# Layer 1 projections of a two-layer block: one sequence at a time, rewritten over two sequences at a time

## What was changed

The hardware loop becomes nine unrolled turns; in turn b TensorE, VectorE and ScalarE work on sequence b and finish sequence b - 1. The taps of q are multiplied into the weights once, and q is made by four matmuls that add to one bank, each reading the input shifted by one token more. The taps of k and v read PSUM directly, without a copy; the first tap covers all tokens and each later one starts a token further on. TensorE reads the input where it lies (GpSimd's copy goes). The gate beta of all 8 sequences is made ahead of the first turn, with one sigmoid. The products go tile by tile with the heads innermost, so consecutive ones use different groups of 32 rows. Buffers that are stored get a second copy, with semaphores of their own. Of the diff only the lines that come in are shown, with their surroundings; those that go are in the listing above.

```diff
+        k_ps, v_ps, q_ps = ps[0:3]
+        tok_ps = {"q": ps[3], "k": ps[4], "v": ps[5]}
+        turn_ps = [ps[6], ps[7], ps[5]]
+        m_ps = [ps[0], ps[1], ps[2], ps[6]]
+        beta_ps, short_ps = ps[7], ps[7]
...
+        beta = sb("beta", [P, B, NB * HL])
         ss, rt, rn = (sb(n, [P, 2, NB * HL]) for n in ("ss", "rt", "rn"))
...
+        qn = sb("qn", [P, NB, P])
+        kn, kb, vb = ([sb(f"{n}{i}", [P, NB, P]) for i in range(2)] for n in ("kn", "kb", "vb"))
+        nT = [[sb(f"nT{i}{j}", [P, S]) for j in range(3)] for i in range(2)]
+        m = [sb(f"m{i}", [P, HL, NB, P]) for i in range(2)]
...
+            def project(b):
+                after(pe, m_ready, b - 1)
+                for bank, name, i in ((k_ps, "k", 1), (v_ps, "v", 2)):
+                    nc.tensor.matmul(bank[:, :], w[:, i * P:(i + 1) * P], st["hsT"][:, seq(b)], start=True, stop=True)\
+                        .then_inc(proj_done[name], 1)
+                if b == 0:
+                    pe.wait_ge(wq_ready, 1)
+                for sh in range(KC):
+                    last = nc.tensor.matmul(q_ps[:, sh:S], wq[:, KC - 1 - sh, :], st["hsT"][:, b * S:(b + 1) * S - sh],
+                                            start=sh == 0, stop=sh == KC - 1, skip_group_check=True)
+                last.then_inc(proj_done["q"], 1)
+
+            def turn_normed(b):
+                pe.wait_ge(norm_ready, b + 1)
+                pe.wait_ge(kept, b + 1)
+                for i, src in enumerate((qn, kn[b % 2], kb[b % 2])):
+                    for t in range(NB):
+                        last = nc.tensor.transpose(turn_ps[i][:, tile(t)], src[:, t, :], st["ident"][:, :])
+                last.then_inc(nT_done, 1)
+
+            def turn_raw(b):
+                for name in ("k", "q", "v"):
+                    pe.wait_ge(silu_ready[name], b + 1)
+                    if name == "v":
+                        after(pe, nT_ready, b)
+                    for t in range(NB):
+                        last = nc.tensor.transpose(tok_ps[name][:, tile(t)], chan[name][:, tile(t)], st["ident"][:, :])
+                    if name == "q":
+                        last.then_inc(pair_done, 1)
+                last.then_inc(tok_done, 1)
+
+            def products(b):
+                pe.wait_ge(nT_ready, b + 1)
                 for t in range(NB):
...
+                    for h in range(HL):
+                        hh = slice(h * CH, (h + 1) * CH)
+                        last = nc.tensor.matmul(m_ps[h][:, tile(t)], nT[b % 2][2][hh, tile(t)], nT[b % 2][1][hh, tile(t)],
+                                                start=True, stop=True)
+                        if t == NB - 1:
+                            last.then_inc(m_done, 1)
+
+            def turn_short(b):
                 pe.wait_ge(short_ready, b + 1)
...
                 for t in range(NB):
...
+                    last = nc.tensor.transpose(short_ps[:, tile(t)], shT[:, tile(t)], st["ident"][:, :])
                 last.then_inc(sh_done, 1)
...
+            for n in range(NT):
+                last = nc.tensor.matmul(beta_ps[:, n * HL:(n + 1) * HL], st["hsT"][:, tile(n)],
+                                        w[:, 3 * P:3 * P + HL], start=True, stop=True)
+            last.then_inc(beta_done, 1)
+            for b in range(B + 1):
+                if b < B:
+                    project(b)
+                if b:
+                    turn_normed(b - 1)
+                if b < B:
+                    turn_raw(b)
+                if b:
+                    products(b - 1)
+                if b < B:
+                    if b == 0:
+                        pe.wait_ge(beta_ready, 1)
+                    turn_short(b)
...
+            for j in range(KC):
+                last = nc.vector.tensor_tensor(wq[:, j, :], w[:, 0:P], taps[:, j, :], ALU.mult)
+            last.then_inc(wq_ready, 1)
+            heads = lambda ap: ap.rearrange("p (g e) -> p g e", e=CH)
+            flat = lambda ap: ap.rearrange("p t (h e) -> p (t h) e", e=CH)
+
+            def convolve(b, name, bank, i):
+                v.wait_ge(proj_done[name], b + 1)
+                v.wait_ge(silu_ready[name], b)
+                step(nc.vector.tensor_scalar(conv[name][:, :], bank[:, :], cw[:, i, KC - 1:KC], None, ALU.mult))
+                for sh in range(1, KC):
+                    op = nc.vector.scalar_tensor_tensor(out=conv[name][:, sh:], in0=bank[:, 0:S - sh],
+                                                        scalar=cw[:, i, KC - 1 - sh:KC - sh], in1=conv[name][:, sh:],
+                                                        op0=ALU.mult, op1=ALU.add)
+                    if sh < KC - 1:
+                        step(op)
+                    else:
+                        op.then_inc(conv_ready[name], 1)
...
+            def masked(b):
+                if b >= 2:
+                    v.wait_ge(m_stored[b % 2], 16 * n_m * (b // 2))
+                for h in range(HL):
+                    v.wait_ge(m_done, b * HL + h + 1)
+                    last = nc.vector.tensor_tensor(m[b % 2][:, h, :, :], m_ps[h][:, :].rearrange("p (t j) -> p t j", j=P),
+                                                   bc(mask[:, :], NB), ALU.mult)
+                last.then_inc(m_ready, 1)
+
+            def normalise(b):
                 v.wait_ge(rt_ready, b + 1)
                 step(nc.vector.reciprocal(rn[:, :, :], rt[:, :, :]))
...
+                v.wait_ge(tok_done, b + 1)
+                after(v, nT_done, b)
+                if b >= 2:
+                    v.wait_ge(tok_stored[b % 2], 48 * (b // 2))
+                z = b % 2
+                betas = bc(beta[:, b, :], CH, 2)
+                nc.vector.tensor_tensor(flat(qn[:, :, :]), heads(tok_ps["q"][:, :]), bc(rn[:, 0, :], CH, 2), ALU.mult)
+                step(nc.vector.tensor_tensor(flat(kn[z][:, :, :]), heads(tok_ps["k"][:, :]), bc(rn[:, 1, :], CH, 2), ALU.mult))
+                nc.vector.tensor_tensor(flat(vb[z][:, :, :]), heads(tok_ps["v"][:, :]), betas, ALU.mult)
+                nc.vector.tensor_tensor(flat(kb[z][:, :, :]), flat(kn[z][:, :, :]), betas, ALU.mult).then_inc(norm_ready, 1)
+
+            for b in range(B + 1):
+                step.restart()
+                if b < B:
+                    convolve(b, "k", k_ps, 1)
+                    convolve(b, "v", v_ps, 2)
+                    shorten(b)
+                    if b == 0:
+                        v.wait_ge(beta_ready, 1)
+                        step(nc.vector.tensor_scalar(beta[:, :, :], beta[:, :, :], 1e-6, None, ALU.max))
+                    squares(b)
+                if b:
+                    masked(b - 1)
+                if b < B:
+                    normalise(b)
...
+            a.wait_ge(beta_done, 1)
+            nc.scalar.activation(beta[:, :, :], beta_ps[:, 0:NT * HL].rearrange("p (b g) -> p b g", b=B), ACT.Sigmoid)\
+                .then_inc(beta_ready, 1)
+            a.wait_ge(zero, 1)
+
+            def activate(b, name, src):
+                a.wait_ge(conv_ready[name] if name != "q" else proj_done["q"], b + 1)
+                after(a, tok_done, b)
+                if name == "v":
+                    after(a, short_ready, b)
+                nc.scalar.activation(chan[name][:, :], src[:, :], ACT.Silu).then_inc(silu_ready[name], 1)
+
+            def copy_turned(b):
+                z = b % 2
+                a.wait_ge(nT_done, b + 1)
+                if b >= 2:
+                    a.wait_ge(m_done, (b - 1) * HL)
+                    a.wait_ge(chan_stored[z], 32 * (b // 2))
                 for i in range(3):
...
+                    last = nc.scalar.copy(nT[z][i][:, :], turn_ps[i][:, :])
+                last.then_inc(nT_ready, 1)
...
+            def roots(b):
+                a.wait_ge(pair_done, b + 1)
+                after(a, ss_ready, b)
+                after(a, norm_ready, b)
+                for i, name in enumerate(("q", "k")):
+                    last = nc.scalar.activation(sq[:, i, :], tok_ps[name][:, :], ACT.Square)
+                last.then_inc(sq_ready, 1)
                 a.wait_ge(tok_done, b + 1)
...
+                nc.scalar.copy(st["vd"][:, b * (NB + 1) + 1:(b + 1) * (NB + 1), :], tiles(tok_ps["v"][:, :]))
                 a.wait_ge(ss_ready, b + 1)
                 nc.scalar.activation(rt[:, :, :], ss[:, :, :], ACT.Sqrt).then_inc(rt_ready, 1)
...
+
+            def keep(b):
                 a.wait_ge(sh_done, b + 1)
...
+                nc.scalar.copy(st["short"][:, b * NB:(b + 1) * NB, :], tiles(short_ps[:, :])).then_inc(kept, 1)
+
+            for b in range(B + 1):
+                if b < B:
+                    activate(b, "k", conv["k"])
+                    activate(b, "q", q_ps)
+                    activate(b, "v", conv["v"])
+                if b:
+                    copy_turned(b - 1)
+                if b < B:
+                    roots(b)
+                    keep(b)
...
+    a["cwq"] = l("q_cw").T.reshape(1, KC, P)
```

(138 more changed lines are left out.)

## The program it belongs to

```python
def _short_conv(x, w):                       # w: 4 taps a channel, causal
    xp = jnp.pad(x, ((0, 0), (K - 1, 0), (0, 0)))
    return _silu(sum((xp[:, j:j + L, :] * w[:, j] for j in range(K))))
q_in = _short_conv(hidden_states @ q_w.T, q_cw)
k_in = _short_conv(hidden_states @ k_w.T, k_cw)
v_in = _short_conv(hidden_states @ v_w.T, v_cw)
beta = jnp.maximum(jax.nn.sigmoid(hidden_states @ b_w.T), 1e-06)
local_short = _fir_conv(v_direct, fir_short_w)   # 5 causal taps
q, k = _l2norm(q), _l2norm(k)                # by head
v, kb = v * beta, k * beta
M = jnp.where(strict_lower, kb @ k.T, 0.0)   # by head and chunk of 32 tokens
...
```

## Where the time went without the edit

| what | value |
|---|---|
| time, median of 3 runs | 4223.95 us (4221.42 to 4224.21) |
| the profiled execution's own time | 4226.62 us |
| its span in the trace | 4224.9 us |
| TensorE (PE) busy over the span | 2747.4 us, 65% |
| VectorE (DVE) busy | 1918.7 us, 45% |
| ScalarE (ACT) busy | 1367.1 us, 32% |
| mean granted TensorE clock | 0.764 of full speed |
| the stage of the change, first projection to last mask | 2231.9 us to about 2507 us of the span |

### Profiler output for the unedited kernel

One profiled execution on the slowest core, in us unless ns is written; L12 is line 12 of the kernel. 1 busy time (PEld: TensorE's weight loads), 2 busy tenths in 40 slices (PEclk: granted clock), 3 DMA queues, 4 the chain that ended last, 5 costly groups with the idle time before them and its releaser, 6 DMA issues. The chain is left out here.

```text
span 4224.9 us, 46524 instructions
## 1 busy us (share of the span) xinstructions
PE 2747.4 (65%) x16137; PEld 1745.2 (41%) x16137; DVE 1918.7 (45%) x3619; ACT 1367.1 (32%) x2816; POOL 724.5 (17%) x956
## 2 busy tenths in 40 slices
PE   2368879999999626999944559898344310555552
PEld 1134435555555323444433338788222210444441
DVE  3378766666666443333335558122555561111113
ACT  2246645555555422333343320000333220111111
POOL 1222115555555200000000000000100005111110
PEclk7679989999999858999955555667566555777776
DMA  1121100000000020000021123310000301222222
GB/s 57 53 54 36 42 26 3 4 4 4 4 4 1 19 66 19 13 14 5 0 63 39 48 73 101 84 45 15 4 0 0 90 0 61 66 70 70 70 70 83
DMA packets 186183, 156.25 MB, mean 37 GB/s; under 512 B 54426, under 2 KB 166797, under 8 KB 185565
## 3 DMA queue, kind: packets, MB, share of 16 engines
q1 hardware_dynamic: 177242, 142.53, 12.0%
q0 software_dynamic: 4544, 9.35, 0.7%
q10 hardware_dynamic: 4224, 2.10, 0.2%
HBM read 111.86 MB, written 47.22 MB: 38 GB/s over the span
## 5 line engine op out<-in xcount | busy, mean ns | idle before, releaser
L2447 DVE TENSOR_TENSOR f_act<-f_silu,f_gu 128x256 f32<-128x256 f32 x156 | 65.7, 421 | 568.6 <-ACT f_silu L2426 568.4
L1276 DVE TENSOR_TENSOR x_hg<-x_h,x_g_ps 128x512 f32<-128x512 f32 x248 | 170.7, 688 | 329.6 <-PE x_y_ps L1221 296.8
L938 ACT ACTIVATE a_p<-a_s_ps,a_nmax 128x512 f32<-128x512 f32 (+3 forms) x512 | 268.1, 542 | 129.1 <-DVE a_nmax L854 129.1
L854 DVE TENSOR_REDUCE a_nmax<-a_s_ps 128x2 f32<-128x1024 f32 (+3 forms) x256 | 205.1, 822 | 170.0 <-PE a_s_ps L755 166.5
L1261 ACT ACTIVATE x_h<-x_h_ps,x_w 128x512 f32<-128x512 f32 x256 | 175.8, 687 | 324.1 <-PE x_g_ps L1217 296.2
L1213 PE MATMUL x_h_ps<-x_anT,x_w 128*128 128x512 f32 x512 | 263.6, 598 | 25.3 <-DMA x_gT<-gT_d 24.7
L912 POOL TENSOR_SCALAR a_p<-a_p,a_rden 128x512 f32<-128x512 f32 (+3 forms) x512 | 263.9, 536 | 12.1 <-DVE a_rden L861 11.9
L2377 PE MATMUL f_x<-ident,f_xr 128*128 128x128 f32 x78 | 26.3, 443 | 350.5 <-DMA f_xr<-sorted_d 350.5
L1221 PE MATMUL x_y_ps<-x_hg,x_w 128*128 128x512 f32 x496 | 253.1, 592 | 0.0
L554 DVE TENSOR_REDUCE a_shift<-a_s_ps 128x2 f32<-128x1024 f32 (+3 forms) x256 | 202.1, 820 | 53.9 <-PE a_s_ps L461 51.8
L2426 ACT ACTIVATE f_silu<-f_gu 128x256 f32<-128x256 f32 x156 | 59.9, 384 | 487.7 <-PE f_gu L2389 485.2
(11 more groups left out here) (433 smaller groups left out, 5901.6 us busy)
## 6 DMA issues: line engine op xcount, KB each, us to landing
f_w<-in_wgud SPq DMA_DIRECT2D x39, 768.0 KB
l_band<-in_fir_long SPq DMA_DIRECT2D x16, 768.0 KB
parts_d<-p_parts SPq DMA_DIRECT2D x16, 384.0 KB, 2.5
a_qs<-parts_d SPq DMA_DIRECT2D x96, 64.0 KB
a_ks<-parts_d SPq DMA_DIRECT2D x96, 64.0 KB
sorted_d<-in_fill SPq DMA_DIRECT2D x1, 5031.0 KB
f_xr<-sorted_d SPq DMA_DIRECT2D x39, 129.0 KB
x_w<-in_w SPq DMA_DIRECT2D x8, 514.0 KB
```

The costliest lines, as they stand in the source:

```text
L854: last = nc.vector.tensor_reduce(nmax[g % 4][:, 2 * at:2 * at + 2], s_ps[g % 2][:, :, c:c + width(i)], AX.X, ALU.max, negate=True)
L938: last = nc.scalar.activation(p[g % 4][:, h, c:c + width(i)], s_ps[g % 2][:, h, c:c + width(i)], ACT.Exp, bias=nmax[g % 4][:, col], accum_ ...
L1276: nc.vector.tensor_tensor(hg[q][:, :], h[q][:, :], g_ps[q][:, :], ALU.mult).then_inc(hg_ready, 1)
```

## A guess before measuring

The chain through one sequence was taken as the bound; with two overlapped, seven turns of 22.5 us, 18 for the first, 8 for beta, 11 for the last half make 195 us against 275 us: 4145 us, range 4112 to 4175 us.

## Timing with the edit

The kernel now needs 2.7% less time.

The changed kernel takes 4106.09 us (median of 4 runs, 4104.09 to 4108.71) against 4222.68 us for the kernel before in the same runs: the ratio is 0.9726, 95% interval 0.9709 to 0.9743. The profiled execution's span is 4106.0 us.

What follows compares the result with a forecast made beforehand.

Steps and rivals of the forecast that it cites:

- the overlap brings a large gain, and VectorE keeps some 16 us a turn: Overlapping two sequence chains saves 80 us; VectorE sheds one convolution, about 2.8 us, leaving some 16 us a turn.
- a cycle of 23.6 us over TensorE sets the turn, so 22.5 us: Projections 9, turning back 3, turning q, k, v 4, products 5.1, masks 2.5: 23.6 us, taken as 22.5 us.
- The products were put at 5.1 us or less: Products in the TensorE cycle: 5.1 us or less a turn; interleaved row groups may shorten them.
- The masks were put behind all of the products: Masks in the TensorE cycle: 2.5 us, added after the products' 5.1 us or less.
- The projections were put at 9 us: Six projection matmuls of 512 columns on TensorE: about 1.5 us each at the old clock, about 9 us a turn.
- the turning back and forth at 7 us: Transposes in the TensorE cycle: turning back 3 us, turning q, k and v 4 us with the wait for ScalarE's copies.
- the next stage, 93% busy at a clock of 0.56: Sign from the following stage: busy yet at clock 0.56, so little was counted on from a higher clock.
- a higher clock would let VectorE hold the turn at 18 us: A higher clock would shorten TensorE's part until VectorE's 16 us and its waits hold the turn at 18 us.
- 8 us for all the beta products: Beta products of all sequences, ahead of the first turn: 8 us, from 0.95 us a sequence before.
- 18 us forecast: The first turn, before the seven steady turns: about 18 us.
- 11 us: The last half turn, after the seven steady turns: 11 us.
- at worst the unrolled code and the doubled waits stall each turn by over 12 us: Other side: stalls over 12 us, turns of 35 us again, kernel at 4240 us; chance 0.03 for slower by over 0.2%.

## Review

### Why the gain was larger than forecast

**What made the kernel faster.** A turn here is the work on one sequence of 512 tokens. The main cause is that two sequences are in work at once, so that VectorE no longer waits for the others. With the order of work put back to one sequence at a time, and all else kept, the kernel took 4174.2 us against 4106.1 us changed and 4223.3 us before: 68 of the 117 us are the overlap. The other 49 us are a chain that became shorter in itself: one sequence at a time it took 26.5 us a turn instead of 34.4 us, 63 us in eight turns, less 14 us for the beta products, which now run alone ahead of the first turn. Of the 7.9 us the products are 3.0 us (5.13 to 2.09 us) and VectorE's own work 2.7 us (18.85 to 16.11 us). Of the rest the traces show two places: from the first projection to the first tap 2.1 us instead of 2.7 us, without the copy out of PSUM, and from the last scaling to the turning back 0.1 us instead of 1.4 us, since this no longer waits for a copy on ScalarE. Only the products were run by themselves.

**Forecast: the overlap brings a large gain, and VectorE keeps some 16 us a turn.** Right, and more so than forecast. VectorE is busy 15.85 us in a turn of 17.0 us. Its work is what binds: with q's four taps given back to VectorE the turn grew by 3.0 us to 20.0 us and the kernel took 4133.1 us, and with three of q's four matmuls left out of TensorE's work it took 4107.5 us, no change.

**Forecast: a cycle of 23.6 us over TensorE sets the turn, so 22.5 us.** This is the step that failed. The turn is 17.0 us, and seven turns make 38.5 us of difference, the miss of 37 us and a little more, which the beta products gave back. What sets the turn is VectorE's own work. The cycle over TensorE shrank beneath it: from the first projection to the end of the products it took 12.9 us (2309.07 to 2321.93 us), with 2.5 us for the masks 15.4 us instead of 23.6 us, and the products then lay ready for 1.6 us until VectorE came to mask them. Three things in the sum were wrong.

- The products were put at 5.1 us or less and take 1.17 us. In the old kernel with only the order of the products changed they took 2.09 us instead of 5.13 us, at the same lower level of the clock, so 3.0 us come from neighbouring products on different groups of 32 rows. In four of its eight turns they ran at the higher level and took 1.17 us, so the last 0.9 us are the clock. The Trainium skill, "TensorE: Matmul & The Clock Gate", section "Part 3: Packing small matmuls — row/col tiling", says that products on different row groups run at the same time and gives 3.07 times for four of 32 rows and 512 columns; here, with 128 columns and a weight load each, the trace shows 5.13 / 2.09 = 2.5 times, so it agrees that they overlap, at a lower factor. The last half turn of the changed kernel itself, at the lower clock, also has products of 2.09 us.
- The masks were put behind all of the products. With the products in the old order, head by head, they took up to 4.75 us and the kernel took 4108.6 us, no change that can be told: each head has a signal of its own, so VectorE masked the first heads (from 2318.96 us) while TensorE made the last (to 2320.93 us). So it is not the cheaper products that the turn of 17.0 us hangs on.
- The projections were put at 9 us and the turning back and forth at 7 us, all at the clock of before. In the steady turn the granted clock is 0.90. q's four matmuls take 3.95 us, and with the two ahead of them the projections take 7.1 us (2309.07 to 2316.17); a group of four transposes takes 0.60 us instead of 1.06 us. The forecast took the next stage, 93% busy at a clock of 0.56, as a sign that a fuller TensorE gets no more. It wasn't: the old stage's own trace had the higher level for a few microseconds behind the projections, and it was back at 0.50 from 2342 us on, while TensorE waited 3.3 us for the chain (2339.96 to 2343.29 us). The row below is a window of the kernel before, with 0.85 for the clock. With one sequence at a time and the same six matmuls the clock was 0.63; overlapped it was 0.90. The overlap gave the clock, the six matmuls alone did not.

```profile
core 0: us, PE busy (x) PEld busy (x) DVE busy (x) ACT busy (x) POOL busy (x), PEclk, DMA share, GB/s
2338.20:2343.00 4.80, 1.77 (x11) 1.20 (x9) 4.62 (x7) 4.31 (x6) 0.91 (x1) 0.85 0.22 34
```

**Forecast: a higher clock would let VectorE hold the turn at 18 us.** This was named as a way to a faster turn and given too little weight, and the turn then fell below 18 us. TensorE now runs close beneath VectorE: with q's four matmuls done twice, which brought q's SiLU 4.6 us later, the turn grew by 3.3 us and the kernel took 4133.5 us. So 1.3 us are spare before v's SiLU waits behind q's on ScalarE. At the lower level two records of such matmuls start 0.85 us apart (their weight loads at 2310.52 and 2311.37 us). By estimate the eight records of q would then take 6.8 us instead of 3.95 us and cost the turn over 1.5 us. No run held the clock down, so what it is worth to the whole turn is not shown, and its share of the miss stays open. The turn does not need it at its highest: with one matmul for q, and with the products head by head, the clock was 0.80, and the time the same.

**Forecast: 8 us for all the beta products.** They took 13.8 us (2229.86 to 2243.67). The 0.95 us a sequence of before was measured right behind the projections, at the higher clock: a weight load took 0.19 us there and takes 0.33 us here, where TensorE sat idle for 7.3 us ahead of them and the clock stayed at 0.50 through all of them. This 5.8 us went the other way. The first turn (17.4 us to the end of its scaling for 18 us forecast) and the last half turn (9.3 us, 2379.8 to 2389.1 us, for 11 us) were nearly right, so the terms measured give 13.8 + 17.4 + 7 x 17.0 + 9.3 = 159.5 us, for the 195 us of the forecast. Two of their rows:

```profile
...
2229.86 13.81 PE L1530 MATMUL q_ps<-q_w,hsT 128*128 128x4 f32 x64 [7.31 <-DMA q_mask<-in_mask_m]
...
2384.39 2.09 PE L1518 MATMUL q_ps<-q_nT 32*128 32x128 f32 x32 [1.65 <-ACT q_nT L1649]
```

**Forecast: at worst the unrolled code and the doubled waits stall each turn by over 12 us.** They did not. VectorE's idle time in a steady turn is 1.15 us, and 0.70 us of it is the wait for v's SiLU.

### What to carry to other kernels

Before a pipeline is priced, list for each engine the sum of its own work a turn: the largest sum is where the turn ends up, if the other cycles shrink below it. A cycle over TensorE has to be priced at both levels of its clock, with the row of the kernel in which it stands at the higher one, since the overlap that is being priced may itself raise it. And a cheaper step is worth its time only where it is on the path: exchanging the two loops of the products gave 28 us on the single chain and nothing that could be measured once VectorE set the turn.

### What the runs showed of the hardware

- Sixteen float32 products of 32 x 128 by 128, each with its weight load, took 5.13 us with four in a row on the same 32 rows and 2.09 us with the row groups in turn, at the lower clock level. At the higher one those in turn took 1.17 us.
- The granted clock changes within a turn. Behind the idle 3.1 us ahead of the projections the first matmuls still ran at the lower level (0.57 over 2309.1 to 2312.2 us) and from 2316 us on it was 1.00. Over a whole turn it was 0.63 with six matmuls of 512 columns in 26.5 us, 0.67 with three in 20.0 us, 0.80 with three in 17.0 us and 0.90 with six in 17.0 us. It stayed at 0.50 through the 13.8 us of the beta products (4 columns each), in which TensorE was busy without a break.
- The first tap, a multiplication by one scalar a partition, takes VectorE 0.74 us reading PSUM and took 0.49 us reading SBUF; the later taps, with two operands, take 0.75 us instead of 0.76 us. Reading PSUM directly cost 0.25 us a convolution, and the copies of 0.59 us on ScalarE are gone.
- A ScalarE table load took 1.28 us each time; in the steady turn both run ahead of the activation that needs them, in time in which ScalarE would wait anyway. The Trainium skill, "ScalarE: Activation LUTs", section "What ACT_TABLE_LOAD costs", gives 1283 ns for the load, which is the figure in this trace; it adds a drain of about 1380 ns, which the timeline of ScalarE doesn't show: in the first turn the load starts at 2254.13 us, right at the end of a copy, and behind the load of 2248.82 us the SiLU starts at 2250.11 us, right at its end. The measurement decides: a switch of tables costs 1.28 us here.
